# Self-attention block: two heads in lockstep by query halves, products with V in batches of four, denominators as rows

**Profiler page.** The page is one execution under the profiler, slowest core; times in us unless marked ns, Lnnn a source line. Parts: engine busy times, 40 slices in busy tenths (PEclk is TensorE's granted clock), DMA queues, the critical chain, the costliest instruction groups (busy, mean ns, idle before and its releaser), DMA issues. The chain is left out here.

```text
span 5231.4 us, 55554 instructions
## 1 busy us (share of the span) xinstructions
PE 5026.2 (96%) x17224; PEld 2382.3 (46%) x17224; DVE 2347.8 (45%) x3560; ACT 1641.9 (31%) x2081; POOL 2603.2 (50%) x1178
## 2 busy tenths in 40 slices
PE   6999999999999999999999999999999999999998
PEld 2444444444444444444444444444444444444444
DVE  3443534445344453444534445354453534435353
ACT  1332323323233232323323233232332323323232
POOL 0554535546355453554535455454553535545355
PEclk8999999999999999999999999999999999999998
DMA  2111111111111111111111111111111111111111
GB/s 62 28 41 45 33 55 25 41 49 32 55 29 39 43 33 53 33 41 37 35 54 35 47 29 37 49 37 50 26 35 51 35 53 25 41 45 33 51 27 43
DMA packets 111308, 211.07 MB, mean 40 GB/s; under 512 B 17664, under 2 KB 19712, under 8 KB 110976
## 3 DMA queue, kind: packets, MB, share of 16 engines
q1 hardware_dynamic: 110976, 206.90, 14.5%
HBM read 105.13 MB, written 34.08 MB: 27 GB/s over the span
## 5 line engine op out<-in xcount | busy, mean ns | idle before, releaser
L871 POOL TENSOR_TENSOR key_sum<-key_sum,prob 128x1024 f32<-128x1024 f32 x768 | 1822.2, 2373 | 1300.6 <-ACT prob L682 1299.6
L767 DVE TENSOR_REDUCE mx<-spare 128x1 f32<-128x512 f32 x2048 | 1402.4, 690 | 1963.6 <-PE spare L554 1956.0
L682 ACT ACTIVATE prob<-scores 128x1024 f32<-128x1024 f32 x1024 | 1047.1, 1024 | 2079.2 <-PE pv L599 1979.4
L599 PE MATMUL pv<-prob,v_all 128*64 128x512 f32 x4096 | 1134.0, 633 | 14.7 <-ACT prob L682 14.7
L554 PE MATMUL spare<-k_stack,q_twin 128*128 128x512 f32 x2048 | 1072.7, 530 | 53.3 <-ACT recip_t L674 22.6
L497 PE MATMUL spare<-xn,wqkv 128*128 128x512 f32 x2048 | 1032.5, 616 | 7.4 <-ACT xn L646 4.5
L554 PEld LDWEIGHTS spare<-k_stack,q_twin 128*128 128x128 f32 x2048 | 389.7, 193 | 1066.7 <-issue 582.9
L585 PE MATMUL scores<-q_twin,k_stack 128*128 128x512 f32 x2048 | 798.4, 472 | 0.2 <-DMA q_aug<-neg_max 0.2
L588 PE MATMUL scores<-q_aug,k_aug 65*128 65x512 f32 x2048 | 659.0, 403 | 0.0
L868 POOL TENSOR_TENSOR key_sum<-prob 128x1024 f32<-128x1024 f32 x128 | 301.8, 2358 | 708.3 <-ACT prob L682 698.7
L497 PEld LDWEIGHTS spare<-xn,wqkv 128*128 128x128 f32 x2048 | 368.6, 191 | 427.7 <-issue 324.9
(11 more groups left out here) (56 smaller groups left out, 2023.8 us busy)
## 6 DMA issues: line engine op xcount, KB each, us to landing
xt<-in_x SPq DMA_DIRECT2D x128, 256.0 KB, 2.7
k_aug<-k_stack SPq DMA_DIRECT2D x128, 256.0 KB, 3.1
q_twin<-q_twin SPq DMA_DIRECT2D x128, 256.0 KB, 3.0
side<-recip_dram SPq DMA_DIRECT2D x128, 256.0 KB, 3.5
prob<-in_x SPq DMA_DIRECT2D x128, 256.0 KB, 2.7
out<-prob SPq DMA_DIRECT2D x128, 256.0 KB, 2.0
wqkv<-in_w_qkv SPq DMA_DIRECT2D x4, 768.0 KB, 7.4
q_aug<-neg_max SPq DMA_DIRECT2D x128, 4.0 KB
```

What stands on the lines that cost most here:

```text
L599: mm = pe.matmul(pv[D * i:D * i + D, h % 2, :], v, prob[:, s % 2, half(i)], start=(kt == 0), stop=(kt == TT - 1))
L682: act.activation(prob[:, s % 2, :], scores[:, s % 2, :], ACT.Exp, scale=SCALE).then_inc(s_exp, 1)
L767: dve.tensor_reduce(mx[:, qt, i:i + 1], bank, AX_X, ALU.max).then_inc(taken, 1)
L871: pool.tensor_tensor(total, total, prob[:, s % 2, :], ALU.add).then_inc(s_sum, 1)
```

**Starting point.**

| | before |
|---|---|
| time, median of 3 runs | 5219.84 us (5217.01 to 5223.45) |
| the profiled execution | 5233.11 us, its span 5231.4 us |
| mean granted TensorE clock | 0.971 |
| TensorE matmul busy | 5026.2 us (96%), 17224 matmuls |
| TensorE weight load busy | 2382.3 us (46%) |
| VectorE busy | 2347.8 us (45%) |
| of that, the maxima (line 767) | 2048 times 690 ns |
| of that, one of the four q/k instructions (line 759) | 735 to 753 ns |
| ScalarE busy | 1641.9 us (31%) |
| GpSimd busy | 2603.2 us (50%) |

**Reference program.**

```python
B, H, W, C = x.shape                      # 16, 32, 32, 512
L, nh = H * W, C // HEAD_DIM              # 1024, 8
factor = 1.0 / np.sqrt(np.sqrt(HEAD_DIM))
xf = x.reshape(B, L, C)
qkv = group_norm(xf, gamma, beta) @ w_qkv + b_qkv
q, k, v = jnp.split(qkv, 3, axis=-1)
q, k, v = (heads(q) * factor, heads(k) * factor, heads(v))
scores = jnp.einsum('bhqd,bhkd->bhqk', q, k)
attn = jax.nn.softmax(scores, axis=-1)
out = jnp.einsum('bhqk,bhkd->bhqd', attn, v)
out = out.transpose(0, 2, 1, 3).reshape(B, L, C)
return (xf + out @ w_out + b_out).reshape(B, H, W, C)
```

**Change tried.** A step now takes both heads of a pair for one half of the queries. There are five `prob` buffers, and the product with V is issued for four steps at once, at every fourth step. The denominators are made by a stationary of ones, 128 x 64, that leaves each sum on 64 partitions; ScalarE copies them, VectorE takes reciprocals of 128 x 128 in four pieces, one behind each of four steps, and multiplies them with the product out of PSUM. The transposition, the two transfers through DRAM, the copies of the product and GpSimd's multiplication go. VectorE runs the jobs in the order of the list; the reordering around `late` goes.

```diff
-LAG = 2
+NG = NPAIR * NHALF
+STEPS = NG * TT
+BATCHED = 4
+NPROB = 5
+NCHUNK = 4
 NSLOT = 4
 NRES = 4
...
-    for h in range(NH - 1):
-
-        at = 8 * h + 10
+    for g in range(NG - 1):
+
+        at = TT * g + 10
         behind[at] = ahead[at] + behind[at]
-        ahead[at] = [("denominator", h)]
-        behind[at + 1].append(("reciprocal_row", h))
+        ahead[at] = [("denominator", g)]
+        for c in range(NCHUNK):
+            behind[at + 1 + c].append(("reciprocal", g, c))
+        behind[at + NCHUNK].append(("divide", g))
     tail = ahead[STEPS]
...
+        prob = sb("prob", [P, NPROB, L])
         key_sum = sb("key_sum", [P, 2, L])
-        recip = sb("recip", [P, TT])
-        recip_t = sb("recip_t", [TT, P])
-        side = sb("side", [P, L])
...
+        def at_step(s):
+
+            pair, rest = divmod(s, NHALF * TT)
+            return pair, rest // TT, rest % TT, s // TT
+
+        def slot_of(pair, e):
+            return 2 * (pair % (NSLOT // 2)) + e
 
...
             def shift_row(body, job):
 
-                h = job[1]
+                pair, i = divmod(job[1], NHALF)
                 sp.wait_ge(s_taken[body.bank(job)], body.done(job))
-                sp.dma_start(q_aug[D:D + 1, h % NSLOT, :].bitcast(F32).rearrange("a (t p) -> a t p", p=P),
-                             neg_max[:, :].bitcast(F32)
-                             ).then_inc(s_shift, 16)
-
-            def recip_rows(body, job):
-
-                h = job[1]
-                rows = slice(D * (h % 2), D * (h % 2) + D)
-                sp.wait_ge(s_taken[body.bank(job)], body.done(job))
-                sp.dma_start(recip_dram[h % 2, :, :], recip_t[:, :]).then_inc(s_recip_row, 16)
-                sp.wait_ge(s_recip_row, body.b * (16 * NH) + 16 * (h + 1))
-                sp.dma_start(side[rows, :],
-                             recip_dram[h % 2, :, :].rearrange("(a t) p -> a (t p)", a=1).broadcast_to([D, L])
-                             ).then_inc(s_recip_all[h % 2], 16)
+                for e in range(2):
+                    sp.dma_start(q_aug[D:D + 1, slot_of(pair, e), half(i)].bitcast(F32).rearrange("a (t p) -> a t p", p=P),
+                                 neg_max[e * (TT // 2):(e + 1) * (TT // 2), :].bitcast(F32)
+                                 ).then_inc(s_shift, 16)
 
...
                 elif kind == "denominator":
 
-                    h = job[1]
-                    pe.wait_ge(s_sum, body.b * (NH * NSUM) + NSUM * (h + 1))
-                    for qt in range(TT):
-                        mm = pe.matmul(bank[:, qt:qt + 1], key_sum[:, h % 2, tile(qt)], ones[:, 0:1],
+                    g = job[1]
+                    pe.wait_ge(s_sum, body.b * (NG * NSUM) + NSUM * (g + 1))
+                    for e in range(2):
+                        mm = pe.matmul(bank[D * e:D * e + D, :], ones[:, :], key_sum[:, g % 2, half(e)],
                                        start=True, stop=True)
-                elif kind == "reciprocal_row":
-
-
-                    pe.wait_ge(s_o, body.b * NH + (job[1] + 1))
-                    made = ("denominator", job[1])
-                    if body.bank(made) != body.bank(job):
-                        pe.wait_ge(s_taken[body.bank(made)], body.done(made))
-                    mm = pe.transpose(bank[0:TT, 0:P], recip[:, :], ident[:, :])
                 mm.then_inc(s_filled[body.bank(job)], 1)
...
             def step_scores(b, s):
-                h, kt = s // TT, s % TT
-                slot = h % NSLOT
+                pair, i, kt, g = at_step(s)
                 if kt == 0:
-                    pe.wait_ge(s_shift, b * (16 * NH) + 16 * (h + 1))
+                    pe.wait_ge(s_shift, b * (32 * NG) + 32 * (g + 1))
                 if s >= 2:
                     pe.wait_ge(s_exp, b * STEPS + (s - 1))
-                for i in range(NHALF):
-                    pe.matmul(scores[:, s % 2, half(i)], k_stack[:, slot, tile(kt)], q_twin[:, slot, half(i)],
+                for e in range(2):
+                    slot = slot_of(pair, e)
+                    pe.matmul(scores[:, s % 2, half(e)], k_stack[:, slot, tile(kt)], q_twin[:, slot, half(i)],
                               start=True, stop=False)
-                for i in range(NHALF):
-                    mm = pe.matmul(scores[:, s % 2, half(i)], k_aug[:, slot, tile(kt)], q_aug[:, slot, half(i)],
+                for e in range(2):
+                    slot = slot_of(pair, e)
+                    mm = pe.matmul(scores[:, s % 2, half(e)], k_aug[:, slot, tile(kt)], q_aug[:, slot, half(i)],
                                    start=False, stop=True)
                 mm.then_inc(s_scores, 1)
 
-            def step_pv(b, s):
-                h, kt = s // TT, s % TT
-                if kt == 0 and h > 1:
-                    pe.wait_ge(s_o, b * NH + h - 1)
-                v = v_all[:, kt, D * h:D * h + D]
-                pe.wait_ge(s_exp, b * STEPS + (s + 1))
-                for i in range(NHALF):
-                    mm = pe.matmul(pv[D * i:D * i + D, h % 2, :], v, prob[:, s % 2, half(i)],
-                                   start=(kt == 0), stop=(kt == TT - 1))
-                mm.then_inc(s_pv, 1)
+            def steps_pv(b, first_step):
+                for s in range(first_step, first_step + BATCHED):
+                    pair, _, kt, g = at_step(s)
+                    if kt == 0 and g > 1:
+                        pe.wait_ge(s_o, b * NG + g - 1)
+                    pe.wait_ge(s_exp, b * STEPS + (s + 1))
+                    for e in range(2):
+                        mm = pe.matmul(pv[D * e:D * e + D, g % 2, :], v_all[:, kt, pair * P + D * e:pair * P + D * e + D],
+                                       prob[:, s % NPROB, half(e)], start=(kt == 0), stop=(kt == TT - 1))
+                    mm.then_inc(s_pv, 1)
 
...
                     if s == STEPS:
-                        pe.wait_ge(s_exp, body.b * STEPS + STEPS)
-                    for n, job in enumerate(ahead):
-                        if s == STEPS and n in last_pv:
-                            step_pv(body.b, s - LAG + last_pv.index(n))
+                        steps_pv(body.b, s - BATCHED)
+                    for job in ahead:
                         do(body, job)
-                    if LAG <= s < STEPS:
-                        step_pv(body.b, s - LAG)
+                    if 0 < s < STEPS and s % BATCHED == 0:
+                        steps_pv(body.b, s - BATCHED)
                     for job in behind:
                         do(body, job)
...
-                if kind == "reciprocal_row":
-                    if job[1] > 0:
-                        act.wait_ge(s_recip_row, body.b * (16 * NH) + 16 * job[1])
-                    act.activation(recip_t[:, :], bank[0:TT, 0:P], ACT.Copy).then_inc(taken, 1)
+                if kind == "denominator":
+                    g = job[1]
+                    if g > 0:
+                        act.wait_ge(s_o, body.b * NG + g)
+                    act.activation(den[:, :], bank, ACT.Copy).then_inc(taken, 1)
 
             def step_exp(b, s):
                 act.wait_ge(s_scores, b * STEPS + (s + 1))
-                if s >= 2:
-                    h, kt = (s - 2) // TT, (s - 2) % TT
-                    act.wait_ge(s_pv, b * STEPS + (s - 1))
-                    act.wait_ge(s_sum, b * (NH * NSUM) + NSUM * h + max(kt, 1))
-                act.activation(prob[:, s % 2, :], scores[:, s % 2, :], ACT.Exp, scale=SCALE).then_inc(s_exp, 1)
+                if s >= NPROB:
+                    g, kt = (s - NPROB) // TT, (s - NPROB) % TT
+                    act.wait_ge(s_pv, b * STEPS + (s - NPROB + 1))
+                    act.wait_ge(s_sum, b * (NG * NSUM) + NSUM * g + max(kt, 1))
+                act.activation(prob[:, s % NPROB, :], scores[:, s % 2, :], ACT.Exp, scale=SCALE).then_inc(s_exp, 1)
 
             def run(body):
...
-                if kind == "denominator":
-                    dve.reciprocal(recip[:, :], bank[:, 0:TT]).then_inc(taken, 1)
+                if kind == "reciprocal":
+                    _, g, c = job
+                    if c == 0:
+                        made = ("denominator", g)
+                        dve.wait_ge(s_taken[body.bank(made)], body.done(made))
+                    dve.reciprocal(den[:, tile(c)], den[:, tile(c)]).then_inc(s_recip, 1)
+                if kind == "divide":
+                    g = job[1]
+                    pair, i = divmod(g, NHALF)
+                    dve.wait_ge(s_pv, body.b * STEPS + TT * (g + 1))
+                    dve.wait_ge(s_recip, body.b * (NG * NCHUNK) + NCHUNK * (g + 1))
+                    dve.tensor_tensor(o_cat[:, pair, half(i)], pv[:, g % 2, :], den[:, :], ALU.mult).then_inc(s_o, 1)
                 if kind == "out":
                     tt = job[1]
...
-            def take_o(b, h):
-                rows = slice(D * (h % 2), D * (h % 2) + D)
-                dve.wait_ge(s_pv, b * STEPS + TT * (h + 1))
```

(123 more changed lines are left out.)

49 lines of the change are left out of this document (23 added, 26 removed).

**Outcome.** Slower: a run takes 3.6% more time than it did.

The changed kernel takes 5406.37 us (median of 4 runs, 5404.34 to 5408.55); the kernel before takes 5221.65 us beside it. The ratio is 1.0355, 95% interval 1.0337 to 1.0373: slower by 185 us where 240 us less were forecast, and outside the range.

The account below looks back on a forecast made before the run. TensorE was taken to bound the kernel nearly everywhere. From 5220 us, 540 us of saved work and 300 us of new waits gave about 4980 us, with 4780 to 5190 us in 8 of 10 cases.

Parts of the forecast that it names:

- 540 us of saved work: TensorE's stream: batching about 355 us, denominators about 125 us, transposition of the reciprocals and its waits 60 us.
- The waits were forecast at 300 us: TensorE waiting on VectorE: 260 us from exposed reciprocals, 40 us from maxima and the lost reordering.
- TensorE bounds the kernel: TensorE, busy for 96% of the span: what leaves its stream counts in full unless a new wait replaces it.
- The batching: Products with V, four steps at once: entering and leaving narrow stationaries paid once, 0.35 us a step, 1024 steps, about 355 us.
- The denominators and the dropped transposition: TensorE: denominators 1.01 instead of 1.99 us, about 125 us over 128 groups; transposition of reciprocals and its waits, 60 us more.
- reciprocals half exposed: VectorE between batches: reciprocals of 4.1 us a group hold a spare bank; half exposed to TensorE, 2 us a group, 260 us.
- The 40 us term: VectorE: maxima and the lost reordering make TensorE wait 40 us more.
- a step of 1.3 us against 1.4 us of maxima: Between batches: TensorE's step shrinks to about 1.3 us while maxima need 1.4 us of VectorE; a reciprocal there makes TensorE wait.
- The adverse case that was named: VectorE: all reciprocals exposed (525 us), q/k projections blocking maxima in half of 256 cases (190 us): about 5395 us.

Follow-up runs that it names:

- all three repairs: Changed kernel with reciprocals moved into the step with the products with V, VectorE's old order put back, and a one-operand row of maxima: 5203.3 us.

**Why the prediction was wrong.**

The changed kernel took 5406 us where 4980 us were forecast and 5222 us were measured before. The main cause is that TensorE waits for VectorE to read maxima out of the two spare banks: these waits grew from 40 to 335 us, and idle time as a whole from 205 to 521 us. The clock falls during or just behind such waits, and what its lower level costs grew from 135 to 278 us. Together this outweighs 286 us of saved work. Two parts of the change make VectorE late, and either one alone is enough to eat the gain: running VectorE's jobs strictly in the order of the list, and batching the product with V. With both undone, and lockstep and the denominators as rows kept, the kernel took 4999 us, 4.3% less than before. With the list in order added to that it took 5313 us, with the batches added 5369 us, with both 5406 us. The two costs, 314 and 370 us, overlap, since both delay the same reads. That the batches do it by the short steps between them (a step without products with V takes TensorE 1.40 us, and its two maxima take VectorE 1.4 us) is read from the timelines; no run tests it by itself.

Set against the terms of the forecast, two steps failed by size: 540 us of saved work were forecast and 286 us came, and nothing stood for the clock, which cost 143 us more. The waits were forecast at 300 us and came to 316 us, but this agreement is luck, since they were put down to another cause.

Point by point:

- That TensorE bounds the kernel and that work taken from its stream counts unless a new wait replaces it was right; the new waits and the clock replaced all of it.
- The batching was forecast to save 0.35 us a step in all 1024 steps, 355 us. It took what a plain step lasts beyond its passes, 0.46 us, as the price of going into the narrow stationaries and out of them. At the product itself less was to be had: four single products hold TensorE for 4 x 1.01 us before the next wide matmul, a batch of four for 3.59 us, 0.11 us a step. Four plain steps did fall from 10.40 us (4 x 2.60) to 9.38 us (5.18 + 3 x 1.40), 0.26 us a step, but four steps with projections, without their waits, only from 18.60 to 18.13 us, 0.12 us a step. Over the whole kernel TensorE's work fell by about 120 us (4745 to 4625 us with the old order in both). The mechanism was right, the size about three times too large. This is the largest single miss.
- The denominators and the dropped transposition were forecast to give 185 us. TensorE's work fell by 146 us (4891 to 4745 us) with the batches undone and the order kept. The mechanism was right, and about four fifths of the size came.
- The waits were forecast as 260 us from reciprocals half exposed, and only 40 us for the maxima and the lost order together. This step failed in its mechanism. Moving the reciprocals into the batch's step brought 91 us. The 40 us term was the large one: the lost order alone cost the kernel before 146 us (5369 us), and 314 us in the kernel without batches. The forecast treated the reordering as a detail, although the old list reads a maximum ahead of a projection for which ScalarE still has to finish its part: in list order a finished maximum waits in the other bank for ScalarE, for the reading of the projection (1.49 us) and for a reciprocal piece (0.94 us).
- Batching and VectorE's time were seen together in the forecast (a step of 1.3 us against 1.4 us of maxima), but priced at next to nothing. With the order and a faster row of maxima put back, the batches still cost 298 us (5266 against 4969 us): idle 419 against 189 us.
- Nothing in the sum stood for the clock, which went from 135 us of loss to 278 us. Without batches and with the old order it is 50 us, less than before the change, a gain that was not forecast either. Where the falls lie speaks for the new denominators as its cause: in the kernel before, 43 of 49 falls lay at the end of the old ones. No run has them alone.
- The adverse case that was named, all reciprocals exposed and projections blocking the maxima, gave 5395 us, close to the 5406 us measured, but this too is luck: it kept the 540 us of saved work, and took 525 us for reciprocals whose moving brought 91 us.

What stays open: what decides whether the clock falls at a wait. The kernel before with its list in order waits 351 us and loses 116 us to the clock; all 33 falls counted in 13 of its images lie at the end of the old denominators, and none at its new waits of up to 1.6 us. The batched kernel with all three repairs waits 380 us and loses 218 us, with falls at waits of 1.0 to 2.1 us. Batching alone in the kernel before was not tried.

**What to carry to other kernels.**

When an in-order engine frees buffers for the bound engine, cost a new instruction by what stands behind it in that engine's list at that place, not by busy share: VectorE was busy for half the span and still held TensorE up for 6%. A list that reorders jobs around a wait on a third engine is part of the schedule; take it out only after looking at what it keeps apart. Gathering work into batches on the bound engine also gathers the demands on its helpers: check the short steps between the batches against the helper's time in each of them, and try the parts of such a change one by one, since here two of them hid the rest, which was worth 4%. Price a saving at the place that the change alters: what a step lasts beyond its passes was not all to be had there, and only 120 of 355 us came.

**What the runs showed of the hardware.**

VectorE's 128 x 8 maximum of two operands in SBUF waits for GpSimd's running addition. In the changed kernel it took about 168 ns in the 32 cases in which GpSimd was idle at its start; in the 96 in which an addition of about 2.36 us was running it ended 21 to 34 ns after that addition, and took up to 1859 ns. The one-operand reduction to the same result took 169 to 172 ns in all 128 cases. The Trainium skill, page "SBUF — State Buffer", section "Who interferes with whom", says that a VectorE instruction with two inputs in SBUF contends with a GpSimd instruction that reads SBUF, and that a reduction does not; both agree with these runs.

A reciprocal of 128 columns in SBUF took 935 ns, one of 8 columns out of PSUM 208 ns: 727 ns for 120 columns, about 6 ns a column, where a maximum over 512 columns took 681 ns.

Four narrow passes in their own step held TensorE for 1.01 us, sixteen in a row for 3.59 us: most of the cost of narrow stationaries was in the passes and not in going in and out of them.

The granted clock fell to half in two kinds of places: during or behind TensorE's waits (after a wait of 3.43 us it was 0.50 from 2552 to 2555.3 us), and, in the kernel before, without a long wait, at the end of sixteen matmuls of one column each, which took 1.84 us.
